# The norm guard of a scan as a table of inner products, and the early normalising of rows on ScalarE

### Which function is being tuned?

```python
def step(h, inp):                       # 1024 steps; h is (batch, 256, 8)
    dA = jnp.exp(soft_clamp(dt_t[:, :, None] * A[None], -8.0, 8.0, 0.5))
    h = h * dA + (dt_t * x_t)[:, :, None] * B_t[:, None, :]
    hnorm = jnp.sqrt(jnp.sum(h.astype(jnp.float32) ** 2, axis=(1, 2), keepdims=True))
    scale = jnp.minimum(20.0 / (hnorm + 1e-08), 1.0)
    h = jnp.where(t % 10 == 0, h * scale, h)
    y = jnp.einsum('bdn,bn->bd', h, C_t) + D_param * x_t
    return (h, y)
...
x = x + scan(_layernorm(x))
x = x + moe(_layernorm(x))              # 15 experts, top 3, and a shared expert
```

### What does the change do?

The squares and their sums on ScalarE and GpSimd go. In each unit TensorE multiplies the 103 picked columns of the state with themselves, which gives a 103 x 103 table of inner products, its diagonal the squared norms; VectorE adds each unit's table from PSUM to a sum in SBUF (the first one of a batch is copied), and compares the whole table with 399.9 once a batch. A last matmul with ones joins the rows' verdicts. The four instructions that normalise a group's rows move from GpSimd to ScalarE. The order of some work changes: the transposes of normalised rows come later in TensorE's list, the keeping of logits earlier in VectorE's, and TensorE waits for the loaded gate weights only at the first expert slot.

```diff
@@ ScalarE
-                    def square(j):
-                        ...
-                        act.activation(onto[:], state[j % STATES][:, :, 0:T:SEG], ACT.Square).then_inc(sq_taken, 1)
+                    def normalise(g):
+                        act.wait_ge(off_made, g + 1)
+                        wait(act, xn2_turned, KD * (g - 1))
+                        wait(act, xn2_stored[g % 2], 16 * (g // 2))
+                        for i in range(GT):
+                            last = act.activation(xn2[g % 2][:, i, :], y_acc[g // 2 % ACCS][:, g % 2 * GT + i, :],
+                                                  ACT.Identity, bias=off[g % 2][:, i:i + 1], scale=rstd[g % 2][:, i:i + 1])
+                        last.then_inc(xn2_made, 1)
                         if j + 1 < UNITS:
                             tanhs(j + 1)
+                        for g in group_at(j, NORMALISED + 1):
+                            normalise(g)
+                        if j + 1 < UNITS:
                             exps(j + 1, 0)
...
                         if j > 0:
                             scale_y(j - 1)
+                        for g in group_at(j, COPIED):
+                            copy_xnT(g, 1)
                         if j + 1 < UNITS:
                             exps(j + 1, 1)
-                        square(j)
-                        for g in group_at(j, COPIED):
-                            copy_xnT(g, 1)
@@ GpSimd
-                    def add_square(j):
-                        ...
-                            pool.tensor_tensor(sq[b % 2][:], sq[b % 2][:], sq_one[j % 2][:], ALU.add).then_inc(sq_made, 1)
-                    def normalise(g):
-                        ...
-                            last = pool.tensor_scalar(xn2[g % 2][:, i, :], y_acc[g // 2 % ACCS][:, g % 2 * GT + i, :],
-                                                      rstd[g % 2][:, i:i + 1], off[g % 2][:, i:i + 1], ALU.mult, ALU.add)
-                            wait(pool, sq_taken, j - STATES + 1)
+                            wait(pool, gram_done, j - STATES + 1)
-                        if j > 1:
-                            add_square(j - 2)
                         for g in group_at(j, ROOTED):
                             rstds(g)
-                            normalise(g)
@@ TensorE
-                    def add_squares(b):
-                        ...
+                    def gram(j):
+                        wait(pe, gram_added, j)
+                        wait(pe, xnT_made, KD * min(EARLY, (j - 1 - TURNED) // KS + 1))
+                        wait(pe, logits_kept, min(EARLY, (j - 2 - FIRST_SLOT) // KS + 1))
                         for k in range(KD):
+                            h = state[j % STATES][:, k, 0:T:SEG]
+                            last = pe.matmul(gram_in_psum, h, h, start=(k == 0), stop=(k == KD - 1))
+                        last.then_inc(gram_done, 1)
                     def logits(g):
-                        wait(pe, norms_checked, (KS * g + FIRST_SLOT + 1) // N)
+                        wait(pe, gram_added, KS * g + FIRST_SLOT + 2)
                     def turn_xn2(g, k):
...
-                        wait(pe, norms_checked, (KS * g + TURNED) // N)
+                        wait(pe, gram_added, KS * g + TURNED + 1)
-                    pe.wait_ge(s_loaded, 48)
                     for j in range(UNITS):
                         turn(j, 0)
                         turn(j, 1)
-                        if j > 0 and j % N == 0:
-                            add_squares(j // N - 1)
                         for q in slot_at(j):
+                            if q == 0:
+                                pe.wait_ge(s_loaded, 48)
                             fc1(q, 0)
+                        turn(j, 2)
+                        gram(j)
+                        turn(j, 3)
                         for g in group_at(j, TURNED):
                             turn_xn2(g, 0)
-                        turn(j, 2)
-                        turn(j, 3)
-                        for g in group_at(j, TURNED):
-                            turn_xn2(g, 1)
                         for q in slot_at(j):
                             fc1(q, 1)
                             if q % KS == 1:
                                 logits(q // KS)
+                        for g in group_at(j, TURNED):
+                            turn_xn2(g, 1)
@@ VectorE
                     def check(b):
-                        dve.wait_ge(sq_summed, b + 1)
-                        dve.scalar_tensor_tensor(in_bounds[:], norms_in_psum, NORM2_SURE,
-                                                 in_bounds[:], ALU.is_le, ALU.min).then_inc(norms_checked, 1)
+                        dve.wait_ge(gram_added, N * (b + 1))
+                        wait(dve, batch_checked, b)
+                        dve.scalar_tensor_tensor(in_bounds[0:NORMS, :], gram_sum[b % 2][:], NORM2_SURE, in_bounds[0:NORMS, :],
+                                                 ALU.is_le, ALU.min).then_inc(batch_checked, 1)
+                    def add_gram(j):
+                        if j % N == 0:
+                            ...
+                            dve.tensor_copy(gram_sum[j // N % 2][:], gram_in_psum).then_inc(gram_added, 1)
+                        else:
+                            dve.wait_ge(gram_done, j + 1)
+                            dve.wait_ge(gram_added, j)
+                            total = gram_sum[j // N % 2][:]
+                            dve.scalar_tensor_tensor(total, gram_in_psum, 1.0, total, ALU.mult, ALU.add)\
+                               .then_inc(gram_added, 1)
                         scan(j, 0)
+                        for g in group_at(j, FIRST_SLOT + 3):
+                            keep_logits(g)
                         if j > 0:
                             add_y(j - 1, 0)
                             add_y(j - 1, 1)
                         scan(j, 1)
                         if j > 0:
                             add_y(j - 1, 2)
-                        if n == 1 and b > 0:
-                            check(b - 1)
+                            add_gram(j - 1)
                         for g in group_at(j, MEASURED):
                             measure(g)
-                        for g in group_at(j, FIRST_SLOT + 3):
-                            keep_logits(g)
```

More of the change, by code:

```diff
@@ L498, in model_kernel @@
             b_all = [sb(f"b_all{s}", [P, T]) for s in range(BUFS)]
-            sq = [sb(f"state_sq{s}", [P, KD, NORMS]) for s in range(2)]
-            sq_one = [sb(f"sq_one{s}", [P, KD, NORMS]) for s in range(2)]
             ACCS = 3
@@ L503, in model_kernel @@
             y_acc = [sb(f"y_acc{s}", [P, TB, D]) for s in range(2)]
-            all_in = sb("all_in", [P, 1])
+            all_in, row_out = sb("all_in", [P, 1]), sb("row_out", [P, 1])
+            rows_checked, rows_counted = sem("rows_checked"), sem("rows_counted")
             sgate = sb("sgate", [P, KD, E])
@@ L536, in model_kernel @@
             BY_PE = len(STEPS)
-            norms_in_psum = bank[:, SHARED, 64:64 + NORMS]
+            gram_in_psum = bank[0:NORMS, SHARED, 64:64 + NORMS]
             tanh_made, decay_made, u_made = sem("z_tanh"), sem("decay_made"), sem("u_made")
             b_loaded = sems("b_loaded", BUFS)
-            scanned, turned, y_added, sq_made, sq_summed = (
-                sem("scanned"), sem("turned"), sem("y_added"), sem("sq_made"), sem("sq_summed"))
-            sq_taken = sem("sq_taken")
+            scanned, turned, y_added, gram_done = sem("scanned"), sem("turned"), sem("y_added"), sem("gram_done")
             y_scaled, y_pooled = sem("y_scaled"), sem("y_pooled")
-            norms_checked, bounds_clear, checked = sem("norms_checked"), sem("bounds_clear"), sem("checked")
+            gram_added, batch_checked, bounds_clear, checked = (
+                sem("gram_added"), sem("batch_checked"), sem("bounds_clear"), sem("checked"))
+            gram_sum = [sb(f"gram_sum{s}", [NORMS, NORMS]) for s in range(2)]
             acc_loaded, acc_stored = sems("acc_loaded", ACCS), sems("acc_stored", ACCS)
@@ L704, in rstds @@
                         pool.tensor_tensor(off[c][:], minus_mean[:], rstd[c][:], ALU.mult).then_inc(off_made, 1)
-                    def normalise(g):
[L707 to L710, removed]
-                            last = pool.tensor_scalar(xn2[g % 2][:, i, :], y_acc[g // 2 % ACCS][:, g % 2 * GT + i, :],
-                                                      rstd[g % 2][:, i:i + 1], off[g % 2][:, i:i + 1], ALU.mult, ALU.add)
-                        last.then_inc(xn2_made, 1)
                     def add_scaled(j):
@@ L745, in _ @@
                             rstds(g)
-                            normalise(g)
                     add_scaled(UNITS - 3)
-                    add_square(UNITS - 2)
                     add_scaled(UNITS - 2)
-                    add_square(UNITS - 1)
                     add_scaled(UNITS - 1)
@@ L766, in turn @@
```

(39 more changed lines are left out.)

### Where does the old version spend its time?

How to read it: one execution, slowest core, us unless ns; L and a number is a source line. 1 busy time by engine, 2 the same in 40 slices (tenths; PEclk the granted TensorE clock), 3 DMA queues, 4 the chain that set the end, 5 groups by cost and what they waited for, 6 DMA issues and landing times. The chain is left out here.

```text
span 1665.9 us, 25480 instructions
## 1 busy us (share of the span) xinstructions
PE 1396.7 (84%) x5868; PEld 900.6 (54%) x5868; DVE 1117.4 (67%) x2359; ACT 1021.9 (61%) x1908; POOL 1043.1 (63%) x925
## 2 busy tenths in 40 slices
PE   6883568888897889298689677999999999999995
PEld 3331445455464555166466664666666666666663
DVE  5663998898899898365746543446666666666665
ACT  6877878889899887268487662333333333333331
POOL 6886999999999998200300004666666666666662
PEclk9997559899999999599799888999999999999998
DMA  3754243764755543877668533244444444544554
GB/s 140 265 194 167 99 144 114 258 213 161 277 168 162 192 160 142 289 281 268 231 237 274 178 121 126 88 139 141 161 149 163 171 152 158 175 153 150 170 163 148
DMA packets 98877, 297.34 MB, mean 178 GB/s; under 512 B 18096, under 2 KB 19120, under 8 KB 98608
## 3 DMA queue, kind: packets, MB, share of 16 engines
q1 hardware_dynamic: 74512, 223.44, 38.8%
q0 software_dynamic: 19968, 54.55, 9.5%
q10 hardware_dynamic: 4256, 17.71, 2.9%
HBM read 183.98 MB, written 111.67 MB: 177 GB/s over the span
## 5 line engine op out<-in xcount | busy, mean ns | idle before, releaser
L2192 PE MATMUL bank<-arena_dt,xgT 128*128 x832 | 393.9, 596 | 0.1
L2157 POOL DMA_INDIRECT choice_out<-ye,ids x208 | 205.8, 989 | 163.4 <-DVE ye L2292 160.0
L844 DVE TENSOR_TENSOR_SCAN state<-bank,state 128x1024 f32<-128x1024 f32 x128 | 291.5, 2278 | 15.8 <-POOL state L735 14.5
L735 POOL TENSOR_TENSOR state<-arena_x,b_all 128x1024 f32<-128x1024 f32 x128 | 300.3, 2371 | 1.2 <-DVE arena_x L838 1.2
L2258 ACT ACTIVATE gluT<-bank 128x256 f32<-128x256 f32 x208 | 79.7, 383 | 321.8 <-PE bank L2201 321.8
L2278 DVE TENSOR_TENSOR hid<-bank,arena_x 128x512 f32<-128x512 f32 x208 | 143.8, 691 | 183.1 <-PE bank L2192 183.1
L785 PE MATMUL bank<-arena_x,arena_dt 128*128 128x512 f32 x416 | 211.9, 634 | 44.4 <-ACT arena_dt L627 23.3
L2148 POOL DMA_INDIRECT xg<-x_norm,tokens x208 | 202.3, 973 | 70.7 <-issue 60.9
L763 PE MATMUL bank<-ident,state 128*128 128x128 f32 x1024 | 172.2, 316 | 63.6 <-DVE y_acc L853 35.9
L763 PEld LDWEIGHTS bank<-ident,state 128*128 128x128 f32 x1024 | 153.4, 212 | 124.9 <-DVE state L844 61.8
L2209 PE MATMUL bank<-arena_x,gluT 128*128 x832 | 213.9, 380 | 0.0
(11 more groups left out here) (219 smaller groups left out, 2345.0 us busy)
## 6 DMA issues: line engine op xcount, KB each, us to landing
b_all<-bc_rows SPq DMA_DIRECT2D x64, 512.0 KB, 4.4
hid_rows<-arena_dt SPq DMA_DIRECT2D x52, 512.0 KB, 5.3
hidr<-hid_rows SPq DMA_DIRECT2D x48, 512.0 KB, 4.7
y_in<-choice_out SPq DMA_DIRECT2D x32, 768.0 KB, 4.9
xin_in<-in_x SPq DMA_DIRECT2D x16, 512.0 KB, 3.6
x_skip<-xin_in SPq DMA_DIRECT2D x16, 512.0 KB, 2.7
x_norm<-arena_x SPq DMA_DIRECT2D x16, 512.0 KB, 5.4
xm<-x_mid SPq DMA_DIRECT2D x16, 512.0 KB, 3.3
```

The source lines that it names most:

```text
L735: pool.tensor_tensor(state[j % STATES][:, :, here], gT4[:, :, b % KEEP, here], b_all[j % BUFS][:, here].unsqueeze(1).to_broadcast([P, KD, ...
L844: dve.tensor_tensor_scan(h, decay(k), h, 0.0, ALU.mult, ALU.add).then_inc(scanned, 1)
L2157: pool.indirect_dma_start(out=choice_out, out_offset=bass.IndirectOffsetOnAxis(ap=ids[:, j:j + 1], axis=0), in_=ye[c][:], in_offset=None). ...
L2192: last = pe.matmul(bank[:, 2 + s, :], xgT[s][:, k, :], w1[:, k, ds(e_no * (2 * F), 2 * F)], start=(k == 0), stop=(k == KD - 1))
```

### How fast was the old version?

| what | value |
|---|---|
| time, median of 3 runs | 1667.57 us (1659.38 to 1671.02) |
| the profiled execution | 1667.67 us, its span 1665.9 us |
| PE / DVE / ACT / POOL busy over the span | 84% / 67% / 61% / 63% |
| granted TensorE clock, mean | 0.926 |
| scan stage | 149 to 667 us |
| one scan instruction (L844) | 2278 ns, 128 of them |

### What happened to the run time?

The edit cost 3.1% of the run time.

The changed kernel took 1718.32 us (median of 4 runs, 1716.12 to 1719.96), the kernel before 1667.74 us. The ratio is 1.031, with a 95% interval of 1.0271 to 1.035: 50.6 us slower. The profiled execution took 1718.38 us, its span 1716.7 us.

The account below looks back on a forecast made before the run. GpSimd was taken to set the pace, VectorE after the change. 52 units times 0.25 us gain 13 us, the first twelve units lose 3: net 10 to 11 us, so 1657 us, range 1639 to 1673.

Parts of the forecast that it names:

- GpSimd sets the pace: Scan stage beside the expert groups: GpSimd works 7.8 of a unit's 8.0 us and would fall to about 6.6.
- the floor: Busiest engine's work per scan-stage unit: from 7.8 us (GpSimd) to 7.5 (VectorE); 8.0 to 7.5 over 52 units, 26 us.
- The new wait for the shared bank: TensorE waits until VectorE has read the same unit's table from the shared PSUM bank: 1 to 2 us each four units.
- The strongest way to the other side: Bank wait delays second expert matmul and next transposes by 3 us, 13 times: about 1674 us; slower by over 1%: chance 0.12.
- the 13 us of gain: Scan units beside the expert groups: 7.75 us a unit instead of 8.0, 52 times 0.25 us gained.
- TensorE's added work of 0.66 us a unit: Scan stage: four short passes a unit, like the old check's, 0.66 us, bringing TensorE to about 7.4 us.
- VectorE's added read of 0.25 us: One table read a unit brings VectorE to 7.5 us, the busiest; in the first twelve units it costs 3 us.
- ScalarE comes out even: Scan stage: ScalarE loses a square of 0.58 us a unit and gains about as much in normalising.

### Why was the prediction wrong?

The change was forecast to bring the time from 1667.6 to 1657 us. It went to 1718.3 us, 3.1% slower. The main cause is where the table is read in the units in which TensorE also transposes normalised rows, one unit of four. Table and rows share a PSUM bank, so the row transposes wait for VectorE's read, which stood behind a scan and an add. Five steps then followed one at a time before the next unit's transposes could start: the row transposes, ScalarE's copy of them, its copy of the gate half, the second expert matmul (at half clock in most places) and the second row transposes. With the table made and read earlier in just those 13 units, all work kept, the kernel took 1688.3 us: 30 of the 50.6 us. TensorE waited for the read at 8 of the 13 places, 1.9 us at seven of them. At six of these seven, the two scan intervals that follow took 15.7 us together before the change, 19.1 us after it, and 15.7 us again with the early read. The second cause is the new orders of the engines' lists, 15.5 us by themselves.

The forecast had a unit fall from 8.0 to 7.75 us; the mean of units 12 to 59 rose from 8.09 to 8.87 us.

Point by point:

- **"GpSimd sets the pace", so taking 1.2 us a unit from it lowers the floor.** This step failed. With the normalising alone moved to ScalarE (0.55 of the 1.2 us), GpSimd fell from 408 to 377 us busy in 420, and the kernel took 1672.8 us against 1667.5, 0.25% slower. The waits had said so: VectorE waited 9.3 us for GpSimd in the whole stretch and 30.1 us for TensorE's transposes. Busy for 97% of the stretch, GpSimd was seldom waited for; once it was relieved, VectorE's 9.3 us of waiting for it went and its waits for TensorE grew by 6.7 us. The sum had a slip here too: the floor was to fall by 0.3 us a unit, from 7.8 to 7.5, which is 16 us in 52 units, but 26 us were counted, from the measured 8.0 to 7.5. The page "Perfetto Trace Analysis" of the Trainium skill names, under "Identifying the Most-Contended Engine", the engine with the highest occupancy as the one to optimize first; here that engine was GpSimd, unloading it gained nothing, and the measurement decides.
- **The new wait for the shared bank, worth 1 to 2 us in every four units.** The mechanism was right and its size was not. The interval from scan to scan behind such a unit went from 8.02 to 12.15 us in the mean; the one before it gave back 1.4 us. Where TensorE waited 1.9 us for the read, the two together lost 3.4 us. The estimate was about as large as the wait alone and left out what hangs on it: ScalarE's copies in its fixed order, the next transposes behind the expert matmul, and TensorE's clock, which was 1.00 before the 1.9 us of idleness and 0.50 after it, so that the expert matmul took 3.78 us instead of 1.95. From unit 15 on it took 3.2 to 3.8 us at all seven places with the long wait. The strongest way to the other side was this wait, priced at 3 us for 13 times and 1674 us in all. It named the chain, and 3 us is near what was measured (2.75 us for the two intervals together, over all places). But 13 times 3 us is 39 us; against the 13 us of gain that the prediction took, that is 1694 us, and against 26 us 1681, so 1674 does not follow from its own terms. "PSUM — Partial Sum Buffer" of the Trainium skill says, under "PSUM bank collisions raise a hardware error", that PSUM is to be guarded by bank and quadrant and not by address. The kernel guards by bank, and that makes the logits wait for a table in other columns; no run here shows a collision.
- **The new orders.** The prediction gave them no term at all, and no reason for it. The row transposes moved behind the unit's last state transposes and behind the second expert matmul, and a copy moved ahead of an exp. These orders put into the kernel before, with its old guard, made it 1685.0 us against 1669.5: 15.5 us. The kernel with the table read early, which still has these orders, was 20.8 us above the kernel before, so they can account for most of what is left there. They cost 2.0 us for two intervals at every other place, where ScalarE also prepares the next batch, and nothing at the places with the long wait.
- **TensorE's added work of 0.66 us a unit.** Measured: 0.95 us (200 passes took 47.7 us, four in a unit). Mis-sized, but not the cause: with the tables made twice in 51 units, 48 us more of work, the kernel took 1728.3 us, 10 us more.
- **VectorE's added read of 0.25 us.** It took 0.258 us, and 0.16 us from scan to scan in the first eleven units (6.75 to 6.91 us), less than the 0.25 that gave 3 us there. Reading one column instead of 103 (0.149 us) left the whole at 1718.3 us.
- **ScalarE comes out even.** Nearly right: the normalising took 0.593 us an instruction there against 0.555 on GpSimd, and the changed kernel with it back on GpSimd took 1720.1 us, no better than with it on ScalarE (1718.3).

What stays open: about 5 us. In the profiled executions the shared expert's stage behind the scan also took 317 us instead of 312; it took 315 to 319 us in every variant, from one execution each, and no run isolates it. Nor does a run tell the new orders apart, put the table into a bank of its own, or add the table with the old orders.

### What carries over to other kernels?

Before work is taken off the busiest engine, look up who waits for it and for how long: that sum says what there is to gain (9.3 us here), and the busy share does not. When a new result goes into a shared PSUM bank, follow the bank through one whole round in every engine's fixed order: who writes next, behind which long instruction the reader stands, and what queues behind the writer. Put the read directly behind its producer, ahead of the next long instruction, in the units where somebody waits for the bank.

### What did the runs show of the hardware?

- An idle time of 1.9 us on TensorE, straight after a busy stretch at clock 1.00, was followed by a granted clock of 0.50 from 426.4 to 432 us; four matmuls that take 1.95 us took 3.78 us. With the table read early TensorE idled 1.25 us at the same place, at unit 31, and kept 1.00. At unit 39 of that run it idled the same 1.25 us and the clock went to 0.50 (3.66 us for the four matmuls), so the length of the idle time alone did not decide it.
- A product of 103 picked columns (every tenth) with themselves took 373 ns a pass and 277 ns for its weight load, against 286 and 208 ns for a transpose of 128 columns (every fourth): fewer columns and more time. No run says what the distance of the columns has to do with it.
- That product took no longer at half clock: all its 256 passes lie between 363 and 393 ns, at clock 0.50 (148 to 240 us) as at 1.00. Four state transposes took 1.03 us at 0.50 and 0.64 us at 1.00.
